# Causal attention: the chunks of the two halves of the heads in turn

## What was changed

The list of chunks runs over `s` outside and `c` inside, so that the two halves alternate. The first key piece of both halves is loaded by ScalarE's queue and the second of both by SyncE's queue ahead of the loop; the later pieces of each half are loaded when chunk 1, 3, 5 and 7 of that half begins.

```diff
@@ attention_order
-    chunks = [(c, s) for c in range(CC) for s in range(QS)]
+    chunks = [(c, s) for s in range(QS) for c in range(CC)]
@@ causal_attention
-        chunks = [(c, s) for c in range(CC) for s in range(QS)]
+        chunks = [(c, s) for s in range(QS) for c in range(CC)]
...
-        ahead = [(c, k) for c in range(CC) for k in range(len(PIECES))]
-        at_chunk = {(0, s): ahead[s + 1] for s in range(1, len(ahead) - 1)}
+        at_chunk = {(c, 2 * k - 3): (c, k) for c in range(CC) for k in range(2, len(PIECES))}
@@ block.sync
             load_terms(1)
             load_terms(2)
+            load_keys(sp, 0, 1)
+            load_keys(sp, 1, 1)
@@ block.scalar
             load_keys(act, 0, 0)
-            load_keys(act, 0, 1)
+            load_keys(act, 1, 0)
```

## The computation

```python
qkv = x @ w_qkv + b_qkv
q, k, v = jnp.split(qkv, 3, axis=-1)           # 8 heads of 32 channels
att = jnp.einsum('bhqd,bhkd->bhqk', q, k) * (1.0 / math.sqrt(HD))
att = jnp.where(causal[None, None], att, jnp.float32(-jnp.inf))
att = jax.nn.softmax(att, axis=-1)
y = jnp.einsum('bhqk,bhkd->bhqd', att, v)
```

## Baseline

| what | us |
|---|---|
| median of three runs | 2743.63 (2738.82 to 2743.89) |
| the profiled execution's own time | 2738.96 |
| its span in the trace | 2737.2 |
| TensorE matmuls busy | 2375.2 (87%) |
| VectorE busy | 1749.0 (64%) |
| ScalarE busy | 1215.5 (44%) |
| GpSimd busy | 996.4 (36%) |

### Its profile

How to read it: one execution, slowest core, us unless ns; L and a number is a source line. 1 busy time by engine, 2 the same in 40 slices (tenths; PEclk the granted TensorE clock), 3 DMA queues, 4 the chain that set the end, 5 groups by cost and what they waited for, 6 DMA issues and landing times. The chain is left out here.

```text
span 2737.2 us, 83674 instructions
## 1 busy us (share of the span) xinstructions
PE 2375.2 (87%) x36637; PEld 1489.5 (54%) x36637; DVE 1749.0 (64%) x2928; ACT 1215.5 (44%) x2182; POOL 996.4 (36%) x597
## 2 busy tenths in 40 slices
PE   5969597899899975788969699999997389999999
PEld 3747464455555555466756455555556345555554
DVE  4738267799689723664737689968953565555554
ACT  2001012577677841102001368767783165555554
POOL 3606000377667765341500057756785200000000
PEclk9969599899999996887969899999998699999999
DMA  3120415521010033221131641101003533223330
GB/s 105 40 94 24 161 61 152 128 59 33 13 35 16 10 73 132 61 83 51 50 130 61 189 105 47 34 20 27 17 9 97 165 93 95 75 72 91 95 88 14
DMA packets 208569, 198.97 MB, mean 73 GB/s; under 512 B 34776, under 2 KB 205296, under 8 KB 206544
## 3 DMA queue, kind: packets, MB, share of 16 engines
q1 hardware_dynamic: 201700, 189.34, 23.5%
q10 hardware_dynamic: 6496, 4.20, 0.7%
HBM read 141.20 MB, written 62.23 MB: 74 GB/s over the span
## 5 line engine op out<-in xcount | busy, mean ns | idle before, releaser
L1236 ACT ACTIVATE probs<-banks 128x512 f32<-128x512 f32 (+1 forms) x1300 | 707.9, 580 | 205.0 <-PE banks L1323 138.9
L1190 POOL TENSOR_TENSOR pairs<-probs 128x1024 f32<-128x1024 f32 (+1 forms) x288 | 655.2, 2282 | 297.4 <-ACT probs L1236 219.8
L1248 DVE TENSOR_REDUCE top<-banks 128x3 f32<-128x1536 f32 (+5 forms) x364 | 576.5, 1584 | 158.2 <-PE banks L1302 84.2
L1323 PE MATMUL banks<-q_terms,k_terms 97*32 97x256 f16 (+2 forms) x11552 | 480.2, 262 | 19.2 <-issue 10.5
L1342 PE MATMUL banks<-probs,values 128*32 128x256 f32 (+2 forms) x5792 | 406.7, 358 | 18.6 <-issue 15.4
L1323 PEld LDWEIGHTS banks<-q_terms,k_terms 97*32 97x32 f16 x11552 | 242.7, 97 | 223.7 <-ACT probs L1236 109.6
L378 POOL TENSOR_TENSOR scores<-biased,nmask 112x784 f32<-112x784 f32 x112 | 188.5, 1683 | 308.6 <-DVE biased L461 308.1
L1851 PE MATMUL banks<-xs,w_sb 128*128 128x448 f16 x1344 | 274.3, 354 | 7.5 <-DVE xs L1779 5.3
L1873 PE MATMUL banks<-hid,w_sb 128*128 128x448 f16 x1344 | 272.4, 353 | 0.0
L1249 DVE TENSOR_REDUCE top<-banks 128x1 f32<-128x512 f32 (+5 forms) x364 | 226.6, 623 | 0.0
L1791 DVE SCALAR_TENSOR_TENSOR weighed<-gel,up_h,comb_b 128x896 f32<-128x896 f32 x112 | 129.0, 1152 | 142.9 <-ACT gel L1686 142.5
(11 more groups left out here) (188 smaller groups left out, 2707.4 us busy)
## 6 DMA issues: line engine op xcount, KB each, us to landing
comb_b<-comb_rows SPq DMA_DIRECT2D x14, 1792.0 KB
parts<-split SPq DMA_DIRECT2D x56, 224.0 KB, 3.1
q_terms<-parts SPq DMA_DIRECT2D x144, 64.0 KB
wide<-in_x SPq DMA_DIRECT2D x4, 1568.0 KB, 9.4
v_rows<-v_tile SPq DMA_DIRECT2D x112, 56.0 KB, 1.6
q_diag<-in_x SPq DMA_DIRECT2D x4, 1568.0 KB, 11.7
stream_rows<-tiles SPq DMA_DIRECT2D x2, 3136.0 KB, 13.7
v_rows<-v_tile SPq DMA_DIRECT2D x56, 112.0 KB, 3.0
```

Source lines behind the costliest of these rows:

```text
L1190: pool.tensor_tensor(pairs[:, n % PAIRS, :, 0:w], probs[:, step % STEPS, :, 0:w], probs[:, (step + 1) % STEPS, :, 0:w], ALU.add).then_inc( ...
L1236: act.activation(probs[0:keys, step % STEPS, h:h + heads, at:w], scores_at(ps[ST[slot[u] % len(ST)]], s, j, heads), ACT.Exp, scale=rate).t ...
L1248: dve.tensor_reduce(top[0:rows, r % 2, 0:HC - 1, kb], banks[0:rows, TRIO:TRIO + HC - 1, 0:w], AX.X, ALU.max).then_inc(max_done, 1)
L1323: mm = pe.matmul(bank[lane:lane + 32, col + at:col + w], k_terms[c][:, h + k, 128 * tile + lane:128 * tile + lane + 32], q_terms[:, b, h + ...
```

## A guess before measuring

TensorE was taken to bound the attention almost everywhere, so only its gaps could change. Per image +4 at the start, -2.7 for the ramp, -1 at the end: about zero, 2744 us for two images, range 2729 to 2759.

## Measured

Run time stayed within half a per cent, up by 0.50%.

| what | before | after |
|---|---|---|
| median, us | 2741.68 (2735.63 to 2744.35, six runs) | 2753.52 (2750.99 to 2760.86, six runs) |
| the profiled execution's own time, us | 2738.96 | 2757.57 |
| its span in the trace, us | 2737.2 | 2755.8 |
| TensorE matmuls busy, us | 2375.2 | 2384.0 |
| VectorE, ScalarE, GpSimd busy, us | 1749.0, 1215.5, 996.4 | 1749.6, 1214.4, 995.7 |

The ratio is 1.0050 with a 95% interval from 1.0033 to 1.0067: about 12 us slower. The busy times of VectorE, ScalarE and GpSimd are the same, so what was added is waiting, and matmuls at a lower clock: the mean granted clock of the profiled executions is 0.913 before and 0.904 after.

What follows compares the result with a forecast made beforehand.

Steps and rivals of the forecast that it cites:

- slower: Whole kernel, one of three outcomes: faster by over 0.2% 0.32, within 0.2% 0.31, slower 0.37.
- the hole between the halves: Around 740 us, TensorE 4.19 us busy of ten, "issue" waits in the last short chunk; expected to move to the end.
- the second ramp of small chunks: Behind the hole at the change of halves: TensorE idle 2.0 us in 760 to 800; removal gains perhaps 2.7 us per image.
- a shorter end: At the end, the stretch without maxima becomes shorter, which may give 1 us more.
- the start would lose 4 us per image: First wave: 2 x 640 KB more key loads, 6.2 us at 206 GB/s; maxima fill perhaps a third, 4 us lost.
- the reciprocals behind key pieces: Twice as many small chunks send denominators through the queue where GpSimd waited 11.4 us; later pieces less dense; nothing in the sum.
- strongest way to slower: First shift rows wait for all key pieces, small chunks' denominators for the next ones: 7 us lost per image, 2758 us.

## Review

### Why the range held and the centre was wrong

The forecast was 2744 us, no change, in a range of 2729 to 2759, with "slower" as the likeliest of its three outcomes at 0.37; it became 2753.5, about 12 us slower.

The main cause is one place on SyncE's queue. At the first chunk of s = 5 a key piece of 1152 KB is issued just ahead of 128 KB of reciprocals. GpSimd then stood 10.73 us for these reciprocals, ScalarE 4.86 us for GpSimd and TensorE 4.18 us for ScalarE, and the granted clock fell to 0.62. The two chunks of s = 5 took 42.0 and 41.4 us in the two images and not 36.1. With the pieces of s = 3, 5 and 7 issued behind the next reciprocals, and nothing else changed, they took 35.2 us, and the kernel stood at 1.0007 of the kernel before in place of 1.0050.

**That the hole between the halves would move and not go: right.** The hole near 745 us vanished, and the "issue" waits of the 64-column matmuls (2.49 us one of them) are found at the end. Before the change the two short chunks with what stood around them took 39.8 us per image, afterwards 39.7 and 38.7 us together.

**That losing the second ramp of small chunks would bring 2.7 us per image and a shorter end 1 us: about right.** The first three chunks of the second half took 19.0 and 19.1 us and not 21.4, and the end became 0.1 and 1.1 us shorter.

**That the start would lose 4 us per image: right in kind, and nearly in size.** The first sums came 6.0 and 4.6 us later, and the first three chunks of the first half took 8.6 and 3.0 us longer. With the old order of chunks and only the new loads at the start the first sums came 5.5 and 4.8 us later, and that kernel was 0.40% or 10.5 us slower; the shift row of 2 KB was used 7.0 us after its issue behind the pieces and not 3.0. In the new order there is a second form of it: the first wave of the other half stands in TensorE's program ahead of the maxima's row of the first chunk, and waits 3.8 us for its own piece. With the first two pieces of both halves all on ScalarE's queue that wait was still 3.05 us.

**That the reciprocals behind key pieces would not matter on balance, as the pieces come less densely later: the step that failed.** The forecast named this wait as a part of its strongest way to slower, together with late first shift rows, at 7 us lost per image, but its sum gave it nothing. It cost 5.9 and 5.3 us. It also came elsewhere than the forecast looked for it, in the large chunks of s = 5 and not among the small ones, where GpSimd's waits for reciprocals fell from 11.4 to 5.9 us. So the range held in part by luck: the loss of 12 us lies near the 14 us of that way, but most of it comes from another place.

The number of pieces was the wrong thing to look at; what counts is what stands right behind a piece, and whether GpSimd is already there. In the first image of the kernel before only one load of reciprocals stood right behind a key piece, near 510 us: GpSimd waited 3.43 us for it and TensorE then 2.77 us. Behind the other pieces 5 us or more passed before the next such load was issued. In the kernel after, three loads stood right behind or within 1.2 us of a piece, and GpSimd waited 0.0, 0.9 and 10.73 us for them: at the first two it was still at other work nearly all that time. Of the 11.4 us before the change that the forecast took as a warning, 6.96 were for a load issued ahead of a piece, and no stop of TensorE above 1.2 us followed. Why such a wait is covered in one place and stops TensorE in another was not tested.

What the order itself is worth can be put together only roughly. With the later pieces behind the reciprocals the new order has the same early loads that cost 10.5 us in the old order, and still stands at 1.0007 (0.9993 to 1.0021) of the kernel before; in the traces its attention is 8.7 us shorter than that of the old order with these loads. So it returns about as much as its loads cost. Whether a start without that loss would make it faster was not shown; two tries to mend the start left the first sums at 27.6 us or later.

### What to carry to other kernels

When the order of work changes, write down for each DMA queue what follows what: a small load that an in-order engine waits for, issued behind a large prefetch, inherits the time to issue the prefetch (3.6 us here) and a part of the time to move it (2.5 us). Ask where each prefetch falls in the new order, not how many there are; a wait that is covered in one chunk can stop TensorE in another. Prefetches that are wanted much later belong behind the next small load, not ahead of it, and moving the first ones to another issuing engine did not bring the shift row sooner here (5.7 us from issue to use, against 5.8).

### What the runs showed of the hardware

A load of 128 KB took 6.5 us from issue to use behind 1152 KB on the same queue and 4.0 us ahead of them; in the kernel before, behind a piece of the same size, it took 4.9 us. A shift row of 2 KB took 4.8 to 7.0 us behind key pieces on its queue, 5.7 us with these pieces on another engine's queue, 3.0 us in the kernel before and 2.8 us when issued ahead of the pieces.

Near the short chunks, where matmuls have 64 columns, TensorE had repeated "issue" waits of 0.7 to 2.5 us, at full clock as well: in the 10 us around 745 us of the kernel before it had 289 matmuls and was 4.19 us busy. From one wait to the next lay 255 to 257 matmuls and weight loads. What makes them was not tested.
